# Giving the last batch's rows other places in the expert blocks, and moving six fixed block steps behind the last shared product

### What is the reference?

```python
logits = flat @ router_w                        # 1024 tokens, 64 experts
scores = softmax(logits)
_, topk_idx = top_k(logits + router_bias, 4)
topk = take_along_axis(scores, topk_idx); topk = topk / topk.sum(-1)
comb = zeros((n, E)).at[arange(n)[:, None], topk_idx].set(topk)
g = silu(einsum('nd,edf->nef', flat, wg))       # F = 64
u = einsum('nd,edf->nef', flat, wu)
routed = einsum('ne,nef,efd->nd', comb, g * u, wd)
shared = ...                                    # two dense experts of width 256
out = x + routed + shared
# inputs: flat is layer-normed; router_w = normal * 0.02 * 8; router_bias = normal * 0.8
```

### What was edited?

The fixed blocks get a region of their own in the scratch tensor, 32 places for each expert, which is emptied ahead like the other. For batches 0 to 2, rows of place 0 to 31 go there; others stay where they were. For batch 3 a new stage `lift` adds to the place of each row of an expert whatever that expert's first three batches left short of 32, so that its rows begin at place 32 or above; the same amount goes into the expert's count, from which the slots are computed. The fixed rows are then loaded when the scatters of batches 0 to 2 have landed.

Six of the eight fixed steps (`EARLY`) become stages at the end of the list, behind `sh_down.3` and `choose.3`, with `diag` (the sixteen weight diagonals of the final sum, interleaved with the fixed steps before) in front of them; the stages that were in the list keep their order. The intermediate banks of these steps come from the four shared ones (`misc`). Steps six and seven stay behind the list. `MAX_SLOTS` grows from 95 to 126, and with it the widths of the slot tables from 96 to 128. The first spare matmuls grow from 72 to 96, and constant rows of the attention stacks are written elsewhere.

```diff
-QUAD_LOADS = ((0, 2), (2, 4), (4, 8), (8, 12), (12, 16))
+EARLY = 6
+FIRST_WARM = 96
+QUAD_LOADS = ((0, 4), (4, 8), (8, 12), (12, 16))
...
-hot.3 fill.6 rank.3 positions.3 top_max.3 ...
+hot.3 fill.6 lift rank.3 positions.3 top_max.3 ...
-sh_mul.3.2 sh_mul.3.3 send.7.3 exp_hot.3 tiles sh_down.3 choose.3
+sh_mul.3.2 sh_mul.3.3 send.7.3 exp_hot.3 tiles sh_down.3 choose.3 diag.0 diag.1 diag.2 diag.3
+quad_turn.0 quad_turn.1 quad_up.0 quad_silu.0 quad_hidden.0 quad_turn.2 quad_turn_h.0 quad_up.1 quad_silu.1 quad_hidden.1 quad_down.0
...
+quad_turn_h.5 quad_down.5 quad_send.10 quad_send.11
...
-    MAX_SLOTS = E + (PAIRS - E * (QUAD + 1)) // SLOT
+    MAX_SLOTS = E + (PAIRS - TOP * QUAD) // SLOT
...
-        rows_dram = nc.dram_tensor("rows_scratch", (E * N, ROW), F32, kind="Internal").ap()
+        rows_dram = nc.dram_tensor("rows_scratch", (E * (N + QUAD), ROW), F32, kind="Internal").ap()
...
+            sp.wait_ge(pv_done, B * NG)
+            for i in range(2):
+                sp.wait_ge(row_sent[i], 16 * (NT - TB) * TOP // 2)
+            for g, (n0, n1) in enumerate(QUAD_LOADS):
+                for part_of in range(4):
+                    sp.dma_start(quad_rows[part_of * QUAD:(part_of + 1) * QUAD, n0:n1, :], quads[part_of, :, n0:n1, :]) \
+                        .then_inc(quad_here[g], 16)
             for i in range(2):
                 sp.wait_ge(row_sent[i], 16 * NT * TOP // 2)
-            for g in range(2):
-                load_quads(sp, g, range(2))
-            load_quads(sp, 2, range(4))
             misc_wait(sp, ("sh_down", B - 1))
             load_experts(4)
...
+                elif stage == "lift":
+                    pe.wait_ge(consts, 2)
+                    pe.wait_ge(earlier_ok, B)
+                    b = misc_take(pe, s)
+                    pe.matmul(b[:, 0:E], ones_b[:, :], earlier_b[:, :], start=True, stop=True).then_inc(full(s), 1)
...
+                elif stage == "lift":
+                    b = misc_wait(eng, s)
+                    then(V.tensor_scalar(b[:, E:2 * E], b[:, 0:E], -1.0 / P, float(QUAD) / P, ALU.mult, ALU.add))
+                    then(V.tensor_scalar(lift_b[:, :], b[:, E:2 * E], 0.0, None, ALU.max))
+                    eng.sem_inc(lift_ok, 1)
+                    eng.sem_inc(free(s), 1)
+                elif stage == "diag":
+                    g, = a
+                    misc_wait(eng, ("sh_up", B - 1, HC - 1))
+                    for i in range(g * TOP, (g + 1) * TOP):
+                        n = (2 * g + 1) * TOP + i % TOP
+                        V.tensor_scalar(diag[i], ident[:, :], pair_weight[:, n:n + 1], None, ALU.mult).then_inc(diag_ok, 1)
+                elif stage == "quad_turn":
+                    n, = a
+                    if n == 0:
+                        eng.wait_ge(pv_done, B * NG)
+                    keep_turned(n, n + 1, n - 1 if n >= 2 else None)
...
-            warm(WARM[0])
-            for s in range(QS):
-                quad_turn(s)
-                if s < 2:
-                    warm(WARM[s + 1])
-                if s >= 2:
-                    quad_turn_h(s - 2)
-                if s >= 1:
-                    quad_up(s - 1)
-                if s >= 2:
-                    quad_down(s - 2)
+            quad_turn(EARLY)
+            quad_turn(EARLY + 1)
+            quad_up(EARLY)
```

### Where does the old version spend its time?

How to read it: one execution, slowest core, us unless ns; L and a number is a source line. 1 busy time by engine, 2 the same in 40 slices (tenths; PEclk the granted TensorE clock), 3 DMA queues, 4 the chain that set the end, 5 groups by cost and what they waited for, 6 DMA issues and landing times.

```text
span 311.6 us, 8740 instructions
## 1 busy us (share of the span) xinstructions
PE 274.9 (88%) x3086; PEld 217.2 (70%) x3086; DVE 203.6 (65%) x602; ACT 156.8 (50%) x396; POOL 139.2 (45%) x187
## 2 busy tenths in 40 slices
PE   7298998999999999998989997989389999997774
PEld 6168576668767887787659886867267777775753
DVE  4057797787789888776667758566235887782162
ACT  1225145676777658865883533301224787875000
POOL 8413113261262125653882264740516677777200
PEclk9789999999999999999999999999879999999999
DMA  7800592780463005730871284239975444531494
GB/s 239 279 2 2 116 159 20 137 138 5 134 179 114 5 14 163 237 114 21 188 185 53 68 205 135 75 112 265 236 212 155 144 144 133 148 94 68 164 378 138
DMA packets 48886, 41.91 MB, mean 134 GB/s; under 512 B 4851, under 2 KB 45764, under 8 KB 48844
## 3 DMA queue, kind: packets, MB, share of 16 engines
q1 hardware_dynamic: 42240, 30.98, 39.2%
q0 software_dynamic: 3840, 8.43, 8.0%
q10 hardware_dynamic: 2764, 1.94, 2.7%
HBM read 27.54 MB, written 15.79 MB: 139 GB/s over the span
## 4 chain that ended last, share of the span: by engine, by line
PE 50%; DVE 19%; DMA 11%; issue 8%; POOL 5%; ACT 3%; SPq 1%; DVEq 1%; ACTq 1%; POOLq 0%
PE ps_p L741 6%; PE ps_m L678 5%; PE ps_m L667 4%; PE ps_s L732 4%; PE ps_m L511 4%; DMA sb_attention_or_down<-rows_scratch 4%; DMA sb_gate_up<-y_scratch 4%; PE ps_m L470 3%; PE ps_m L761 3%; DVE sb_attention_or_down L1220 2%; DVE sb_m_raw L1229 2%; POOL sb_attention_or_down L1546 2%; PE ps_s L547 2%; PE ps_m L749 2%; DMA rows_scratch<-sb_gate_up,sb_pos_i 2%
## 5 line engine op out<-in xcount | busy, mean ns | idle before, releaser
L1620 POOL DMA_INDIRECT rows_scratch<-sb_gate_up,sb_pos_i x32 | 32.7, 1023 | 18.7 <-issue 7.5
L1229 DVE TENSOR_REDUCE sb_m_raw<-ps_s 128x3 f32<-128x384 f32 x64 | 33.1, 551 | 10.9 <-PE ps_s L550 9.1
L1628 POOL DMA_INDIRECT y_scratch<-sb_flat,sb_pair_i x32 | 31.9, 998 | 9.8 <-issue 8.2
L943 ACT ACTIVATE sb_attention_or_down<-ps_p 128x384 f32<-128x384 f32 x64 | 29.2, 487 | 7.6 <-PE ps_p L570 4.3
L1611 POOL TENSOR_SCALAR_AFFINE_SELECT sb_attention_or_down<-sb_attention_or_down 128x512 f32<-128x512 f32 x32 | 20.4, 648 | 16.6 <-ACT sb_attention_or_down L943 16.4
L1628 POOL DMA_INDIRECT y_scratch<-sb_flat,sb_attention_or_down x16 | 15.9, 994 | 25.7 <-ACT sb_flat L1059 23.0
L1578 POOL TENSOR_TENSOR sb_rstd<-sb_mv,sb_neg_half 128x2 f32<-128x2 f32 x12 | 8.5, 711 | 41.3 <-DVE sb_mv L1166 41.1
L732 PE MATMUL ps_s<-sb_ident,sb_attention_or_down 128*128 128x128 f32 x96 | 18.1, 313 | 7.1 <-DMA sb_attention_or_down<-rows_scratch 6.6
L489 PE MATMUL ps_m<-sb_ident 128*128 128x128 bf16 x296 | 21.3, 227 | 3.4 <-POOLq L1535 1.6
L1431 DVE COPY sb_attention_or_down<-ps_s 128x512 f32<-128x512 f32 x24 | 16.6, 691 | 11.4 <-PE ps_s L732 10.1
L489 PEld LDWEIGHTS ps_m<-sb_ident 128*128 128x128 bf16 x296 | 18.7, 102 | 4.9 <-POOLq L1535 1.6
(11 more groups left out here) (221 smaller groups left out, 706.0 us busy)
## 6 DMA issues: line engine op xcount, KB each, us to landing
sb_attention_or_down<-rows_scratch SPq DMA_DIRECT2D x68, 64.5 KB, 2.9
rows_scratch<-sb_gate_up SPq DMA_DIRECT2D x4, 1032.0 KB, 12.5
sb_gate_up<-in_L_ffn_wg SPq DMA_DIRECT2D x8, 512.0 KB, 4.6
sb_gate_up<-in_L_ffn_wu SPq DMA_DIRECT2D x8, 512.0 KB, 4.2
sb_attention_or_down<-in_L_ffn_wd SPq DMA_DIRECT2D x8, 512.0 KB, 5.4
sb_gate_up<-y_scratch SPq DMA_DIRECT2D x8, 512.0 KB, 7.7
sb_attention_or_down<-rows_scratch ACTq DMA_DIRECT2D x8, 129.0 KB
sb_xres<-in_x SPq DMA_DIRECT2D x4, 256.0 KB, 5.5
```

The source lines that it names most:

```text
L943: A.activation(pt[:, h % PT_SLOTS, :], prob_banks[n % 2][:, 0:3 * P], ACT.Exp, scale=SCALE).then_inc(probs_used, 1)
L1229: V.reduce_max(m_raw[:, h, :], score_banks[n % 2][:, 0:3 * P].rearrange("p (a b) -> p a b", a=3), AX.X) \
L1620: G.indirect_dma_start(rows_dram, bass.IndirectOffsetOnAxis(pos_i[:, n:n + 1], 0), fills[:, T % 2, kk, :], None) \
L1628: G.indirect_dma_start(y_dram, bass.IndirectOffsetOnAxis(places, 0), y_out[:, j % Y_SLOTS, :], None, bounds_check=bound, oob_is_err=False) ...
```

### What were the times without the change?

| | before |
|---|---|
| median of 3 runs | 313.79 us (311.97 to 313.94) |
| profiled execution | 313.5 us, its span 311.6 us |
| mean granted TensorE clock | 0.978 |
| PE busy | 274.9 us (88%) |
| DVE busy | 203.6 us (65%) |
| ACT busy | 156.8 us (50%) |
| POOL busy | 139.2 us (45%) |
| chain of waits | PE 50%, DVE 19%, DMA 11%, issue 8%, POOL 5% |

### What was expected?

Bound by the wait for routed rows after the last shared product, then by sixteen-step groups at TensorE's and GpSimd sends' pace. 313.8 - 2 (fixed phase) + 21.5 (third group) = 333 us, range 327 to 338.

### Did it help?

Run time went up by 9.7%.

The kernel after takes 344.53 us (median of 4 runs, 340.91 to 344.77) against 313.80 us before: a ratio of 1.097, 95% interval 1.088 to 1.105, or 30.7 us more. The span of the profiled execution grew from 311.6 to 342.7 us. The four executions after differ among themselves: three took 344.47 to 344.77 us at a mean granted TensorE clock of 0.964 to 0.970, the fourth took 340.91 us at 0.980.

A forecast was written before the change was run, and what follows sets the result against it.

The forecast's parts named there:

- end 2 us sooner: Fixed phase after the last shared product: removed waits less the added costs, put at 2 us shorter.
- a further group: Slot loop: sixteen sends, 20.8 us, or eight steps, 20.1 us, plus a loop-turn stall; 20 to 24, say 21.5 us.
- a third group of slots: Slot loop: small experts' last-batch rows need slots, so about 72 slots make three groups instead of two.
- The count behind it: Slots: 61 to 63 of 64 used before; some ten of 64 experts need one more, about 72.
- three costs: Fixed phase: diagonals 3.8 us, drain between steps five and six some 2.5 us, lift and longer positions about 1 us.
- the removed waits: Chain between the fixed steps: two row-load waits, 8.50 and 3.27 us, go, though not all comes back.
- The way to the last shared product: Lift and longer positions: claimed to cost VectorE about 1 us.
- The diagonals in front of VectorE's first row copy: VectorE: sixteen diagonal products before its first row copy, two taking 0.47 us, so 3.8 us.
- The drain between step five and step six: Fixed steps: step five drains before step six starts, some 2.5 us on top of the eight steps.

### Why was the prediction wrong in size, and what the runs showed?

The prediction named the right main cause and missed the size: 333 us were forecast, within 327 to 338, and 344.5 were measured. It put the loss at 19.5 us where 30.7 were measured. Two terms of its sum failed. It took the fixed steps (the eight on the first 32 places of each expert) to end 2 us sooner, and the slot sends began 5.6 us later. It priced a further group at 21.5 us, and the group took 25.2 us.

**The main cause is a third group of slots.** The prediction held that experts with few rows in the first three batches would send their last-batch rows to slots that they had not needed, and that a third group of 32 slots would then run. That holds: there are 48 slot sends instead of 32. With a third, empty group added to the kernel before and nothing else changed, it took 338.99 us instead of 313.04, 25.9 us more. With the third group cut from the kernel after and its rows left out, it took 317.43 us instead of 344.53, 27.1 us less. The two runs enclose the cause from both sides.

The count behind it was read wrongly, without harm to the forecast. The prediction took 61 to 63 of 64 slots to be in use before, and about ten experts to need one more each, 72 in all. Of the 32 sends before, the last two are empty and not only the last, so 59 or 60 slots were in use; after the change 79 or 80 are. That is about twenty more, and either count makes three groups.

**The price of a group was too low.** Forecast were 21.5 us, from sixteen sends at 1.30 us or eight steps at 2.51 us with a small allowance for a turn of the loop. The slot sends, first to last, grew by 25.2 us. Sends at 1.29 us make 20.6 of that. For most of the other 4.6 us a limit counts that did not bind in two groups, and that the prediction left out of its sum: in the second and third group SyncE issues the four row loads of a step in 3.3 to 4.2 us, against TensorE's 2.5 to 2.8 us a step. It lives on the 24.6 us by which it starts ahead, of which a wait for a free row buffer takes 4.3. In the third group TensorE waits for rows seven times, 3.9 us in all, and GpSimd runs dry behind it. The kernel before shows the same seven waits, 5.5 us, once it has three groups, and its SyncE had no such wait for a buffer, so there the pace alone uses up the lead. In the third group of the kernel after the DMA engines were busy 44% of 280 to 308 us, so the issuing is late and not the bandwidth. The Trainium skill, Perfetto Trace Analysis, "What 'DMA-bound' means", names a kernel that is bound on the sequencer that issues the transfers, whose track is then solid with DMA slices. This trace agrees in part: behind the one wait the queue waits for nothing between steps, but the four transfers of a step fill 1.9 of its 3.3 us, and the fetching of their addresses and the gaps between instructions take the rest. No run made the issuing faster, so its share is read from the traces and from the waits, not tested alone.

**The fixed steps were forecast 2 us shorter; the slots began 5.6 us later.** This is the larger miss, and the sign was wrong. Two of the three costs that the prediction set against the removed waits were too low.

- The way to the last shared product was taken to lose about 1 us, in the new stage and the longer positions. It lost 4.8 us (206.01 to 210.82 us). About 1.2 us are the wait for the new stage. Most of the rest is older: the second batch's shared product already started 3.6 us late (177.95 against 174.33 us). Far ahead of everything that the prediction looked at, the change had also moved one of the 1 MB emptyings of the scratch rows to a place where it collides with a 24 KB move of row maxima that TensorE waits for: 8.35 us on the chain. TensorE had been about 5 us ahead of the kernel before when that move was issued (45.41 against 50.46 us) and was 0.5 us behind it afterwards (53.89 against 53.34 us); TensorE worked 1.6 of the 8 us up to 54 us, and the granted clock stood at 0.51, its lower level of 1.2 GHz, over 52 to 59 us, where the kernel before had 1.00. With the emptyings issued elsewhere the product behind the move ran 6.3 us sooner, the second batch's shared product was 0.4 us late instead of 3.6, and the last one ran 3.3 us sooner. That kernel took 338.23 us, 6.3 us less; the part beyond 3.3 us came with a full clock between steps five and six, which the kernel cut to two groups had without this edit.
- The diagonals in front of VectorE's first row copy were forecast at 3.8 us and stood there for 3.3 us. Put behind the six steps they left that gap, which shrank to 0.2 us, and the kernel took 340.69 us instead of 344.53, with some overlap between the executions of the two. This part was about right.
- The drain between step five and step six was forecast at 2.5 us above a step. It took 7.1 us, 4.6 above a step: step five's down product, the copy of its result, the turns (transposings of the rows) of steps six and seven and the row copy follow one another there with no other step to fill TensorE. At full clock, in the kernel with the emptyings elsewhere, it still took 6.5 us.

The prediction put nothing on the clock, and it cost up to 3 us more. After 5.6 us without work the first up product of the fixed steps took 1.94 us, where it takes 1.08 at full clock; the granted clock was 0.52 over 219 to 226 us, near its lower level. The up product of step six took 1.94 us too (granted 0.72 over 236 to 248 us). The steps near those two pauses took 3.47, 3.25, 2.84 and 3.55 us instead of 2.51, 3.1 us more in all. The kernel before has one such stretch, behind its wait for rows (0.57 over 222 to 228 us); the kernel after has two.

**What the change was worth where it acts.** The two waits of 8.50 and 3.27 us for the fixed rows did go, as forecast. But from the first fixed up product to that of the first slot step the kernel before took 28.7 us, which is eight steps of 2.51 us and 8.6 us more: so much and not 11.8 us could be won. After the change it took 27.8 us, eight steps and 7.7 us more, 4.6 for the drain and 3.1 for the slow steps. Of the 8.6 us 0.9 are left.

### What carries over to other kernels?

Where the amount of work is counted from data and rounded up to groups, look how full the last group is before changing anything that adds a unit: here four or five free slots out of 64 stood between nothing and 26 us. When a loop gets longer, compare the pace of every engine in it, also of one that only issues transfers and has so far lived on its lead. And a change to scratch traffic has to be followed to where that traffic is issued, which can lie 150 us ahead of the code that the change is about.

### What was not expected of the hardware?

A scatter whose places are all out of range costs GpSimd as much as one with rows: the eight that moved no row behind 310 us in the kernel after took 0.98 to 1.06 us each, 1.28 to 1.57 us apart, where the mean of all 48 is 1.00, and a group of empty slots cost the kernel before 25.9 us. A 24 KB move that met 1 MB writes to the scratch tensor held its user until 8.5 us after it was issued, against 3.0 us where none was under way (issued at 45.41 and 44.65 us, used at 53.89 and 47.62 us). In the kernel before, where such a write was about to land, it was 2.9 us (50.46 to 53.34 us).
